# Graph layer and expert network: the adjacency matrix reaches the chip in another layout, and its row sums are taken by other instructions

## The edit

`kernel()` hands over adj in two layouts: `adj_t`, in pieces with columns on the partitions, and `adj_n`, in tiles of 128 rows by 1024 columns. Pieces are loaded straight into their slots, 512 KB with 4 KB for each partition, so `raw` and all of VectorE's transposes of adj are gone, in both phases; 30 slots take the place of 21 (22 of 13 in the second phase), and fewer parts of `g` and `prod` serve as slots. The row sums of the pieces that the first phase loads come from VectorE, which adds each of them elementwise into `colsum`, then folds, transposes and reduces once for each strip. The sums of the columns further right come from ScalarE, one activation for a tile of `adj_n`, in a ring of four tiles of up to 512 KB; those tiles are loaded at the head of each strip. Each transfer of x and of the output is one DMA instead of four, as the rows of a strip are assigned to partitions in another way.

```diff
-    RAW = 3
-    SLOTS = 21
-    SLOTS2 = 13
+    SLOTS = 30
+    SLOTS2 = 22
...
+    natural = {s: [(s, b, c, max(0, ROWS * (wide_kept(s) + 1) - NATW * c))
+                   for c in range(ROWS * (wide_kept(s) + 1) // NATW, N // NATW) for b in range(B)]
+               for s in range(STRIPS)}
...
+    first_read = {s: [(s, t, h) for t in list(range(wide_kept(s), s - 1, -1)) + list(range(s)) for h in range(2)]
+                  for s in range(STRIPS)}
+    second_read = [(s, t, h) for s in order2 for t in range(wide_kept(s) + 1, STRIPS) for h in range(2)]
...
         def _(sp):
-            for n, (s, q, h) in enumerate(chunks):
-                if n >= RAW:
...
-                sp.dma_start(raw[:, n % RAW, :, :], adj[s, q, h]).then_inc(raw_in[n % RAW], 16)
+            def load(p):
+                before_it = slot_prev[p]
+                if before_it is not None:
+                    sp.wait_ge(piece_used, place[before_it] + 1)
+                    if before_it in added:
+                        sp.wait_ge(summed, added[before_it])
+                s, t, h = p
+                sp.dma_start(slot(p), adj_t[s, t, h]).then_inc(piece_in[slot_of[p]], 16)
+
+            for s in range(STRIPS):
+                for i, (_, b, c, lo) in enumerate(natural[s]):
+                    k = nat_first[s] + i
+                    if k >= NAT:
+                        sp.wait_ge(nat_summed, k - NAT + 1)
+                    sp.dma_start(nat_ring[k % NAT][:, lo:NATW], adj_n[s, b, c, :, lo:NATW])\
+                        .then_inc(nat_in[k % NAT], 16)
+                for p in first_read[s]:
+                    load(p)
+            for p in second_read:
+                load(p)
...
         def _(pool):
-                for a in range(A):
-                    pool.dma_start(out_v[s // TQ, s % TQ, a], x1[SQ * a:SQ * a + SQ, n % 2, :, :])\
-                        .then_inc(stored[n % 2], 16)
+                pool.dma_start(out_v[s], x1[:, n % 2, :, :]).then_inc(stored[n % 2], 16)
...
         def _(act):
-                for i in range(ACT_GROUPS):
...
-                    nc.scalar.activation(discard[:, k % 2, :], raw[:, n % RAW, i, :], ACT.Copy,
-                                         accum_out=part[:, s % 2, i, 2 * q + h:2 * q + h + 1])\
-                        .then_inc(raw_by_act, 1)
+            for s in range(STRIPS):
+                if s >= 2 and natural[s]:
+                    act.wait_ge(sums_row, s - 1)
+                for i, (_, b, c, lo) in enumerate(natural[s]):
+                    k = nat_first[s] + i
+                    act.wait_ge(nat_in[k % NAT], 16 * (k // NAT + 1))
+                    nc.scalar.activation(nat_ring[k % NAT][:, lo:NATW], nat_ring[k % NAT][:, lo:NATW], ACT.Copy,
+                                         accum_out=part[:, s % 2, b, i // B:i // B + 1])\
+                        .then_inc(nat_summed, 1)
...
+                act.wait_ge(sums_row, s + 1)
+                nc.scalar.activation(root[:, :], row_sum[:, :], ACT.Sqrt).then_inc(sums_root, 1)
...
         def _(dve):
-            def turn(n):
...
-                    nc.vector.transpose(dst, src[:, :, :, p[1] % TQ, :]).then_inc(piece_turned, 1)
+            def add(s, i):
+                p = first_read[s][i]
+                dve.wait_ge(piece_in[slot_of[p]], 16 * slot_use[p])
...
+                dve.wait_ge(summed, added[p] - 1)
+                nc.vector.tensor_tensor(colsum[:, s % 2, :, :], colsum[:, s % 2, :, :], slot(p), ALU.add)\
+                    .then_inc(summed, 1)
...
             def finish_sums(s):
+                dve.wait_ge(summed, added[first_read[s][-1]])
+                chain(nc.vector.tensor_tensor(colsum[:, s % 2, 0, :], colsum[:, s % 2, 0, :], colsum[:, s % 2, 1, :],
+                                              ALU.add))
+                chain(nc.vector.transpose(sum_t[:, :], colsum[:, s % 2, 0, :]))
...
+                nc.vector.tensor_reduce(part_q[:, :], sum_t[:, :].rearrange("p (m r) -> p m r", r=SQ), AX.X, ALU.add)\
+                    .then_inc(sums_part, 1)
...
             def multiply(p):
-                pe.wait_ge(piece_turned, landed[p] + 1)
+                pe.wait_ge(piece_in[slot_of[p]], 16 * slot_use[p])
```

More of the change, by code:

```diff
@@ L23, with gnn_ffn_kernel @@
 from concourse import mybir
-def gnn_ffn_kernel(nc, x, adj, gnn_w, router_w, router_b, w1, b1, w2, b2, out):
+def gnn_ffn_kernel(nc, x, adj_t, adj_n, gnn_w, router_w, router_b, w1, b1, w2, b2, out):
     F32, BF16 = mybir.dt.float32, mybir.dt.bfloat16
@@ L34, in gnn_ffn_kernel @@
     A = B = P // SQ
-    G = A * B
-    ROWS = G * SQ
+    ROWS = B * P
     STRIPS = N // ROWS
-    TQ = 4
-    QS = STRIPS // TQ
     HB = B // 2
-    CW = HB * TQ * SQ
+    NATW = 1024
     KEEP = [5] + [4] * 4 + [3] * 4 + [2] * 7
@@ L45, in gnn_ffn_kernel @@
     EPS = 1e-5
-    RAW = 3
-    SLOTS = 21
-    SLOTS2 = 13
+    SLOTS = 30
+    SLOTS2 = 22
     BANKS1, BANKS2 = 6, 4
-    ACT_GROUPS = 11
-    LOOK = 10
+    LOOK = 4
     LATE = 4
@@ L58, in kept, with wide_kept @@
         return t <= s + KEEP[s]
-    chunks1 = [(s, q, h) for s in range(STRIPS) for q in reversed(range(QS)) for h in range(2)]
-    order2 = [s for s in reversed(range(STRIPS)) if not kept(s, STRIPS - 1)]
[L62 to L72, removed]
+    def wide_kept(s):
+        return min(STRIPS - 1, s + KEEP[s])
+    natural = {s: [(s, b, c, max(0, ROWS * (wide_kept(s) + 1) - NATW * c))
+                   for c in range(ROWS * (wide_kept(s) + 1) // NATW, N // NATW) for b in range(B)]
+               for s in range(STRIPS)}
+    nat_first = {s: sum(len(natural[r]) for r in range(s)) for s in range(STRIPS + 1)}
+    NAT_C = max(len(natural[s]) for s in range(STRIPS)) // B
+    first_read = {s: [(s, t, h) for t in list(range(wide_kept(s), s - 1, -1)) + list(range(s)) for h in range(2)]
+                  for s in range(STRIPS)}
+    order2 = [s for s in reversed(range(STRIPS)) if not kept(s, STRIPS - 1)]
+    second_read = [(s, t, h) for s in order2 for t in range(wide_kept(s) + 1, STRIPS) for h in range(2)]
+    loads = [p for s in range(STRIPS) for p in first_read[s]] + second_read
+    left = {s: [p for p in first_read[s] if p[1] < s] for s in range(STRIPS)}
     column = {s: [(r, s, h) for r in range(s + 1) if kept(r, s) for h in range(2)] for s in range(STRIPS)}
     phase1 = [p for s in range(STRIPS) for p in left[s] + column[s]]
-    phase2 = turned_order[len(phase1):]
+    phase2 = second_read
     product = phase1 + phase2
@@ L78, in gnn_ffn_kernel @@
     place = {p: i for i, p in enumerate(product)}
+    added, sums_before = {}, {}
+    total = 0
+    for s in range(STRIPS):
+        sums_before[s] = total
+        for i, p in enumerate(first_read[s]):
+            total += i != 0
+            added[p] = total + (i == 0)
     def ends(part):
@@ L92, in gnn_ffn_kernel @@
     before = {s: place[(left[s] + column[s])[max(0, len(left[s]) - LATE)]] for s in range(STRIPS)}
+    NAT_AT = 12
     slots = [("turned", k, len(product)) for k in range(SLOTS)]
[L94 to L98, removed]
-        free = [k for k in slots if place[p] < k[2] and (i < N1 or k[1] < SLOTS2)]
-        k = min(free, key=lambda k: (last[k], k[2]))
-        slot_of[p], slot_free[p] = k, last[k] + 1
-        last[k] = place[p]
+    slots += [("g", s, before[s]) for s in range(0, NAT_AT, 2)]
+    slots += [("prod", s, done_1[s]) for s in range(0, NAT_AT, 2)]
+    slot_of, slot_prev, slot_use = {}, {}, {}
+    last = dict.fromkeys(slots)
+    uses = dict.fromkeys(slots, 0)
+    for i, p in enumerate(loads):
+        free = [k for k in slots if place[p] < k[2] and (i < N1 or k[1] < SLOTS2)]
+        k = min(free, key=lambda k: (-1 if last[k] is None else place[last[k]], k[2]))
+        slot_of[p], slot_prev[p] = k, last[k]
+        uses[k] += 1
+        slot_use[p] = uses[k]
+        last[k] = p
+    for s in range(STRIPS):
+        for p in first_read[s]:
+            assert slot_prev[p] is None or place[slot_prev[p]] <= place[column[s][-1]]
     saved_1 = {s: s + 1 for s in range(STRIPS)}
@@ L109, in gnn_ffn_kernel @@
     for s in range(STRIPS):
-        save_at.setdefault(max(t for t in range(STRIPS) if kept(s, t)) + 1, []).append(s)
+        save_at.setdefault(wide_kept(s) + 1, []).append(s)
     ffn = [s for s in range(STRIPS) if s not in order2] + order2
@@ L117, in gnn_ffn_kernel @@
         assert s not in order2 or start[n] >= done_2[s] - 1 - N1
+    assert min(b - a for a, b in zip(start, start[1:])) > STEP[4]
     steps_at = {}
@@ L137, in gnn_ffn_kernel @@
     TAIL = end + 1
-    x_v = x.rearrange("(q a b t r) f -> q t a r b f", q=QS, a=A, b=B, t=TQ, r=SQ)
-    out_v = out.rearrange("(q a b t r) f -> q t a r b f", q=QS, a=A, b=B, t=TQ, r=SQ)
+    x_v = x.rearrange("(s p b) f -> s p b f", s=STRIPS, b=B)
+    out_v = out.rearrange("(s p b) f -> s p b f", s=STRIPS, b=B)
     ctx = ExitStack()
@@ L154, in gnn_ffn_kernel @@
         prod = sb("prod", [P, STRIPS, ROWS])
+        colsum = sb("colsum", [P, 2, HB, ROWS])
```

(137 more changed lines are left out.)

6 lines of the change are left out of this document (removed).

## What the kernel has to compute

```python
# x: 8192 x 128, adj: 8192 x 8192 float32 (256 MiB), 32 experts of 128 -> 32 -> 128
d = jnp.sum(adj, axis=1) ** (-0.5)                 # every row sum of adj
A_norm = d[:, None] * adj * d[None, :]
x = x + relu(A_norm @ layernorm(x) @ W)
xf = layernorm(x)
idx = argmax(xf @ router_w.T + router_b)           # one expert for each row
h = relu(einsum(xf, W1[idx]) + b1[idx])
x = x + relu(einsum(h, W2[idx]) + b2[idx])
```

## Where the time went without the edit

| | before |
|---|---|
| median of 3 runs (lowest, highest) | 1385.42 us (1385.14, 1387.22) |
| the profiled execution: its own time, its span | 1390.01 us, 1388.2 us |
| TensorE busy | 1191.0 us (86%) |
| VectorE busy | 1015.8 us (73%) |
| ScalarE busy | 736.1 us (53%) |
| read from HBM | 378.69 MB |
| share of DMA in the chain that ended last | 13% |

### Its profile

How to read it: one execution, slowest core, us unless ns; L and a number is a source line. 1 busy time by engine, 2 the same in 40 slices (tenths; PEclk the granted TensorE clock), 3 DMA queues, 4 the chain that set the end, 5 groups by cost and what they waited for, 6 DMA issues and landing times.

```text
span 1388.2 us, 13366 instructions
## 1 busy us (share of the span) xinstructions
PE 1191.0 (86%) x3826; PEld 603.2 (43%) x3826; DVE 1015.8 (73%) x1381; ACT 736.1 (53%) x3172; POOL 112.7 (8%) x217
## 2 busy tenths in 40 slices
PE   0111674799989999999999999999999999999997
PEld 0000231244334444444444444555555555555555
DVE  3776578778978898898897936766677667576744
ACT  6888777788777696685576602222222222222223
POOL 1000000000000000000000001111111111111111
PEclk9956787999989999999999999999999999999999
DMA  9999998999999999887877967655555365555200
GB/s 348 374 400 395 369 356 348 370 370 363 373 339 347 359 355 351 293 341 284 326 281 281 356 279 266 257 198 197 197 197 197 137 258 197 197 197 198 76 16 16
DMA packets 32297, 383.75 MB, mean 276 GB/s; under 512 B 6152, under 2 KB 6368, under 8 KB 9696
## 3 DMA queue, kind: packets, MB, share of 16 engines
q1 hardware_dynamic: 25344, 369.11, 69.8%
q0 software_dynamic: 6528, 13.69, 3.3%
q10 hardware_dynamic: 352, 0.10, 0.0%
HBM read 378.69 MB, written 4.19 MB: 276 GB/s over the span
## 4 chain that ended last, share of the span: by engine, by line
PE 70%; DMA 13%; DVE 11%; ACT 4%; issue 1%; POOL 0%; DVEq 0%; SPq 0%; ACTq 0%
PE bank L605 50%; DMA raw<-in_adj 12%; PE bank L667 8%; PE bank L683 8%; DVE turned L468 4%; ACT discard L365 4%; DVE part L493 3%; DMA turned<-in_L_ffn_W 2%; DVE g L468 1%; PE bank L633 1%; DVE prod L468 1%; PE bank L647 1%; DVE xs L453 1%; PE bank L641 1%; PE bank L692 0%
## 5 line engine op out<-in xcount | busy, mean ns | idle before, releaser
L605 PE MATMUL bank<-turned,g 128*128 128x512 f32 x1644 | 743.4, 600 | 29.8 <-DVE turned L468 29.1
L365 ACT ACTIVATE discard<-raw 128x256 bf16<-128x256 f32 x1408 | 563.0, 402 | 66.4 <-DMA raw<-in_adj 65.7
L468 DVE STREAM_TRANSPOSE turned<-raw 128x1024 f32<-128x1024 f32 x411 | 479.1, 1213 | 11.7 <-DMA raw<-in_adj 6.9
L605 PEld LDWEIGHTS bank<-turned,g 128*128 128x128 f32 x1644 | 308.5, 192 | 391.8 <-issue 342.4
L365 ACT ACTIVATION_READ_ACCUMULATOR discard<-raw 128x1 f32 x1408 | 264.9, 188 | 0.0
L493 DVE TENSOR_REDUCE part<-raw 128x5 f32<-128x1280 f32 x128 | 187.0, 1466 | 92.0 <-DMA raw<-in_adj 91.9
L556 DVE SCALAR_TENSOR_TENSOR turned<-turned 128x512 f32<-128x512 f32 x128 | 96.0, 751 | 130.2 <-ACT turned L418 129.5
L683 PEld LDWEIGHTS bank<-turned 128*128 128x128 f32 x1024 | 129.1, 192 | 38.3 <-issue 38.0
L418 ACT ACTIVATE turned<-bank,b_t 128x512 f32<-128x512 f32 x128 | 87.9, 687 | 108.9 <-PE bank L667 108.9
L683 PE MATMUL bank<-turned 128*128 128x128 f32 x1024 | 131.7, 277 | 0.0
L303 POOL DMA_DIRECT2D xs<-in_x x128 | 70.3, 556 | 717.6 <-DVE g L475 713.4
(11 more groups left out here) (73 smaller groups left out, 446.8 us busy)
## 6 DMA issues: line engine op xcount, KB each, us to landing
raw<-in_adj SPq DMA_DIRECT2D x176, 2048.0 KB, 8.5
xs<-in_x POOLq DMA_DIRECT2D x128, 64.0 KB, 5.4
out<-turned POOLq DMA_DIRECT2D x64, 64.0 KB, 6.3
turned<-in_L_ffn_W POOLq DMA_DIRECT2D x2, 512.0 KB, 17.9
w_sb<-in_L_gnn_W ACTq DMA_DIRECT2D x1, 64.0 KB
turned<-in_L_ffn_b POOLq DMA_DIRECT2D x3, 16.0 KB, 6.9
rw_nat<-in_L_ffn_router_w ACTq DMA_DIRECT2D x1, 16.0 KB
b_nat<-in_L_ffn_b ACTq DMA_DIRECT2D x1, 4.0 KB
```

The lines of the kernel that those rows point to most:

```text
L365: nc.scalar.activation(discard[:, k % 2, :], raw[:, n % RAW, i, :], ACT.Copy, accum_out=part[:, s % 2, i, 2 * q + h:2 * q + h + 1])\
L468: nc.vector.transpose(dst, src[:, :, :, p[1] % TQ, :]).then_inc(piece_turned, 1)
L605: ins = nc.tensor.matmul(bank[:, :], g[:, t, HB * h + b, :], slot(p)[:, b, :], start=(b == 0 and p in opens), stop=(b == HB - 1 and p in c ...
```

## Timing with the edit

The edit cost 4.0% of the run time.

The change made the kernel slower: 1442.80 us (median of 4 runs, 1437.38 to 1443.58) against 1385.56 us before in the same comparison, a ratio of 1.0404 with a 95% interval of 1.0384 to 1.0424. The forecast was 1378 us, and its range ended at 1408.

What follows compares the result with a forecast made beforehand. The prediction took adjacency loads to bound the first 300 us and TensorE to be full from about 450 us. It summed 1385 - 4 + 10 - 12 - 2 to about 1378 us, range 1355 to 1408.

Steps and rivals of the forecast that it cites:

- The change acts only where the loads set the pace, and VectorE's savings after that bring nothing: First 300 us, paced by adjacency loads: the change can act there; TensorE is busy without a gap from about 450 us.
- Four tiles ahead instead of three chunks cost 1 to 2 us of idle DMA in each of seven strips, 7 to 14 us: While ScalarE waits for a strip's sums: 5.6 us of loading fetched ahead instead of 16.8; 7 to 14 us lost.
- Both engines just keep up with the loads: First phase: VectorE's addition 1.2 to 1.3 us, ScalarE's tile sum about 1.0 us, against 1.4 us for a 512 KB load.
- Many small loads run at 390 GB/s or more: First-phase loads: 390 GB/s instead of 375 makes a strip 43.0 us, 1.7 us less, 12 us over seven strips.
- The end of a strip gets 4 us shorter, 6 us from the last landing to g instead of 9.5: Strip's end: one addition, fold, transpose and reduction, some 6 us; first g and what follows about 4 us sooner.
- The single store saves 2 us at the end: Kernel's end: the last store is one DMA instead of four and saves about 2 us.
- The way to the other side: First-phase loads 5% dearer, 2.2 us a strip, plus idle DMA: about 1405 us; slower by over 0.2% had chance 0.37.
- The terms of the forecast: Whole kernel: 1385 - 4 (strip end) + 10 (idle DMA) - 12 (faster loads) - 2 (store), given as about 1378 us.

Runs made afterwards that it cites:

- the single moves: On the kernel after: four tiles summed ahead, 1391.97 us; ring of six, 1393.22; most additions halved, 1399.27; next strip's layer norm put before the first addition, 1412.98.

## Review

### Why the prediction was wrong

The main cause of the 57 us is the ring of four tiles (2 MB ahead, where the kernel before had three chunks, 6 MB), placed across the joint between two strips, where the engines work in turn. ScalarE, in its own order, waits for a strip's row sums before it sums the next strip's tiles; those sums wait for VectorE, which can only start adding after all tiles of the strip have been loaded. In that wait the ring is full, no load is issued (in the first 300 us the queue of the loads waited 188.1 us for ScalarE and 1.6 us for TensorE), and DMA loses 7 to 10 us in each strip; while the tiles are loaded, the ring holds the loads to 342 GB/s, where a ring of six gave 402. Letting ScalarE sum four tiles ahead of the square root of the row sums, and nothing else, brought the time from 1442.8 to 1392.0 us. A ring of six tiles instead of four, with ScalarE's order untouched, brought it to 1393.2 us. Two different ways to keep loads coming each gave back about 50 of the 57 us.

The steps of the prediction in turn:

- *The change acts only where the loads set the pace, and VectorE's savings after that bring nothing.* Right, apart from the stretch: the lag of g behind the kernel before grew from 4.8 us at the first g to 55.5 at the eighth (437 us) and 57.7 at the eleventh (588 us), where 300 us had been named (31.8 us were lost by then). From the last g to the end of the span it took 570.8 us against 574.9. These 4 us need not come from VectorE: the kernel before with its loads cut to 512 KB had 569.8 us there, with all its transposes.
- *Four tiles ahead instead of three chunks cost 1 to 2 us of idle DMA in each of seven strips, 7 to 14 us.* This is the step that failed. It measured 7 to 10 us of hole a strip, where the kernel before loses 3 to 4, and about 4 us of slow tiles in the early strips, and the lag grew over ten steps and not seven. I had set four tiles, 5.6 us of loading, against a short wait for the sums. But ScalarE sums its last tile of strip 2 by 144.3 us and takes the square root at 169.37: in these 25 us lie the first addition, a layer norm of 2.9 us, 12 more additions of 1.33 us and 3.7 us for the fold and what follows. The pieces' own loads cover a part of it and the four tiles 5 us more; the rest is the hole.
- *Both engines just keep up with the loads.* The sizes were right (1.22 us for an addition, 0.99 us for a tile, 1.28 us for 512 KB at 410 GB/s), and the conclusion was wrong. All tiles stood ahead of all pieces in the order of the loads, so the engines worked in turn, and VectorE was idle 207.2 us for first pieces. Nor did VectorE quite keep up in its turn: it took 1.33 us from one addition to the next and had the layer norm among them, so that it ended 4.6 us behind the last landing. With the loads interleaved and the layer norm moved to fit, the same instructions took 1368.1 us. With most additions halved the kernel took 1399.3 us, so these few us a strip lay on the path, although VectorE was busy for only half the span.
- *Many small loads run at 390 GB/s or more.* They ran at 410 GB/s wherever enough of them were under way, better than I had said; the gain was eaten by the holes. It shows in the interleaved kernel, where g follows g in 42.2 to 44.6 us in the first four steps, against 44.7 and more before.
- *The end of a strip gets 4 us shorter, 6 us from the last landing to g instead of 9.5.* This failed as well. In strip 2 the last piece's load is issued at 145.3 us and lands 15.8 us later, at 161.1 (what DMA moves until 165 are the four tiles of the next strip), and g comes at 169.82: 8.7 us. In the first strip it took 10.0 us. The forecast had one addition behind the last landing; measured were 4.6 us until VectorE was done with the additions, and 4.1 us from there to g. And the first g came at 62.57 us instead of 57.76. With a ring of six it came at 57.57, and with most additions halved at 57.93, so both the ring and the late additions are in it.
- *The single store saves 2 us at the end.* It did not. From the start of VectorE's last instruction to the end of the span it took 1441.8 - 1433.63 = 8.2 us, and 1388.2 - 1381.47 = 6.7 us before. The second phase was shorter ahead of that. What did it was not isolated; the kernel before with 512 KB loads had the same gain in its one profile.
- *The way to the other side: rows of 4 KB or the ring cost 5% of the loads, 1405 us.* The ring was named there, and priced too low. Of the rows, the kernel before with its loads cut to 512 KB and 4 KB rows took 0.43% longer (interval 0.28% to 0.58%), about 6 us. How much of that small price is in the kernel after was not measured.

The gains of the single moves (50.8, 49.6, 43.5 and 29.8 us) add to far more than 57 us. Each shortens the same loop or bridges the same hole, and the gain ends where TensorE's own work sets the steps: 48.3 us for the ninth and 62.0 for the last, before the change as well as in these variants. The terms of the forecast add to 1377 us, not 1378, which changes nothing.

### What to carry to other kernels

Price a ring by two questions: how many bytes are under way while its consumer works (places times size, over landing plus use), and how long the consumer's longest wait in its own order is, whatever it waits for. When two engines share a stream of loads, the order of the loads decides whether they work side by side or in turn; equal shares in blocks are a serial loop, even if each engine by itself is about as fast as the loads. An engine that is busy for half the span can still lengthen the path, and a busy share of DMA near 1 doesn't say that it runs at its rate: look at GB/s in the stage.

### What the runs showed of the hardware

512 KB loads in rows of 4 KB, many of them queued by one engine, held 400 to 420 GB/s on one core; the 2 MB loads in rows of 16 KB of the kernel before ran at 419 to 446 GB/s in most slices between 25 and 100 us but averaged 375 over a strip for their own holes. A DMA share of 0.97 went with 342 GB/s in one stretch and 1.03 with 413 GB/s in the next.

The Trainium skill, "DMA: Bandwidth & Descriptors", section "Anatomy of one DMA", puts a single DMA (there one issued by GpSimd) at about 2.0 us fixed plus its bytes at 436 GB/s; an estimate from it for 512 KB is 3.2 us. The shortest landing of a piece in the kernel after was 3.2 us, which agrees, though these loads are issued by SyncE. The same page of the Trainium skill, section "Measured (HBM→SBUF, 128 partitions, SWDGE, issued from GpSimd)", advises batches of at least 1 MiB for three quarters of the peak. The traces here do not bear that out for queued loads: with enough of them under way, loads of 512 KB reached what the large ones averaged and more.
